# Score masks set by GpSimd after the exponentials, moved steps for the shared bank, and rows that carry their token's shares

### What does this kernel compute?

```
x = x + 0.5 * moe(layernorm(x))
x = x + attention(layernorm(x))
x = x + 0.5 * moe(layernorm(x))

moe(x):  xn = layernorm(x) * gamma + beta;  p = softmax(xn @ Wg.T)
         g1, g2 = the two largest p, each divided by (p1 + p2 + 1e-9)
         return x + g1 * expert1(xn) + g2 * expert2(xn)
expert:  gelu(xn @ W1 + b1) @ W2 + b2
attention: scores = (rope(q) . rope(k)) / sqrt(8), -inf where key > query; softmax(scores) @ v; @ wo
```

### What was edited?

1. `score` no longer adds the causal mask by two further matmuls of 128 columns. GpSimd puts zeros over the exponentials of later keys (`affine_select`, 2 x 128 numbers in each partition, every step), and `weigh` waits for that. GpSimd's other attention work is spread over the steps.
2. Small stages of the shared bank stand at other steps; the bank's order is now worked out by sorting those steps.
3. The rows that are sent to the experts hold the token's share and the second choice's exponential (132 numbers instead of 130). Each expert's result is multiplied by its share as it is copied out of PSUM (`take_y`), and `combine` only adds. The shares are needed before the rows are sent. GpSimd no longer combines two of the eight sequences.

```diff
-ROW = D + 2
+ROW = D + 4
-POOLED = (3, 6)
...
-KEYS_AT, QUERIES_AT = 0, (2, 6, 8, 10)
+ROTATED_AT = 20
+KEYS_AT, QUERIES_AT = 0, (2, 6, 15, 22)
 names = ("make_z", "turn_z", "logits", "choose", "rank", "number", "exp", "shares")
-    return dict(zip(names, (15, 18, 20, 21, 24, 25, 28, 30) if t < SEQS - 1 else (12, 14, 16, 17, 20, 21, 24, 30)))
-FIRST_KEYS_AT, FIRST_QUERIES_AT = 3, (4, 6, 14, 22)
+    return dict(zip(names, (15, 18, 23, 24, 26, 27, 26, 27) if t < SEQS - 1 else (12, 14, 16, 17, 20, 21, 19, 21)))
+FIRST_KEYS_AT, FIRST_QUERIES_AT = 3, (4, 6, 15, 22)
...
             def scatter(f, s, parts=...):
+                    pool.wait_ge(shares_ready, batch_of(f, s) + 1)
...
+            def hide_later_keys(t, k):
+                j, pair = k // 2 % TILES, k % 2
+                diagonal = probs[:, j % 2, 2 * pair:2 * pair + 2, 0:P]
+                pool.wait_ge(exp_done, STEPS * t + k + 1)
+                pool.affine_select(diagonal, diagonal, [[0, 2], [1, P]], ALU.is_ge, 0.0, base=0,
+                                   channel_multiplier=-1).then_inc(masked, 1)
...
             for t in range(SEQS):
-                if t + 2 < SEQS:
-                    norm_scale("a", t + 2)
-                if t > 0:
-                    norm_scale("z1", t - 1)
-                    res_scale(t - 1)
-                    make_res(t - 1)
-                if t + 2 < SEQS:
-                    rotate(t + 2)
-                if t > 0:
-                    scatter(1, t - 1)
+                sent_at = 29 if t < SEQS - 1 else 23
+                for k in range(STEPS):
+                    hide_later_keys(t, k)
+                    if k == 5 and t + 2 < SEQS:
+                        norm_scale("a", t + 2)
+                    if k == 12 and t > 0:
+                        norm_scale("z1", t - 1)
+                        res_scale(t - 1)
+                    if k == 17 and t > 0:
+                        make_res(t - 1)
+                    if k == ROTATED_AT and t + 2 < SEQS:
+                        rotate(t + 2)
+                    if t > 0 and 0 <= k - sent_at < TILES * CHOICES:
+                        scatter(1, t - 1, [k - sent_at])
+                    if t > 1 and 0 <= k + STEPS - 29 < TILES * CHOICES:
+                        scatter(1, t - 2, [k + STEPS - 29])
...
-            for s in POOLED:
-                results = got_of(1, s)
-                (GpSimd: results * share, X + results of choice 0, X + results of choice 1)
...
             def make_shares(n, f, seqs):
+                dve.tensor_copy(rows_of[:, :, :, D + 3], second...)
                 link(dve.tensor_reduce(total, of[:, :, 0:EXPERTS], AX_X, ALU.add))
                 link(dve.scalar_tensor_tensor(sum2, total, GATE_EPS, second, ALU.mult, ALU.add))
                 link(dve.tensor_scalar(sum2, sum2, 1.0, 2.0, ALU.add, ALU.mult))
-                link(dve.reciprocal(dst[:, :, 0], sum2))
-                dve.tensor_tensor(dst[:, :, 1], dst[:, :, 0], second, ALU.mult).then_inc(shares_ready, 1)
+                dve.reciprocal(rows_of[:, :, :, D + 2], sum2...).then_inc(shares_ready, 1)
...
             def combine(f, s):
-                for c in range(CHOICES):
-                    for i in range(TILES):
-                        ins = dve.scalar_tensor_tensor(X[:, s, i], got_of(f, s)[:, i, c], share[:, f, s, i, c:c + 1],
-                                                       X[:, s, i], ALU.mult, ALU.add)
+                link(dve.tensor_tensor(X[:, s], X[:, s], results[:, :, 0], ALU.add))
+                ins = dve.tensor_tensor(X[:, s], X[:, s], results[:, :, 1], ALU.add)
...
             def find_goes(J):
+                link(dve.scalar_tensor_tensor(part_of[:, J % IDS], k[:, :, D + 1], job_expert[:, f, j:j + 1],
+                                              k[:, :, D + 3], ALU.is_equal, ALU.max))
+                dve.tensor_tensor(part_of[:, J % IDS], part_of[:, J % IDS], k[:, :, D + 2], ALU.mult)
...
             def take_y(J):
-                dve.tensor_copy(yb[:, J % YB].rearrange("p i d -> p (i d)"), psum[:, YB_BANK]).then_inc(yb_ready, 1)
+                dve.tensor_tensor(yb[:, J % YB], psum[:, YB_BANK]..., part_of[:, J % IDS, :, None]
+                                  .broadcast_to([P, TILES, D]), ALU.mult).then_inc(yb_ready, 1)
...
             def score(t, k):
                 for i in range(2):
-                    mm(psum[:, bank + i, 0:n], kT[...], q2T[...], start=True, stop=False)
-                for i in range(2):
-                    ins = mm(psum[:, bank + i, 0:P], ident16[:], mask16[:, 1, 0], start=False, stop=True)
+                    ins = mm(psum[:, bank + i, 0:n], kT[...], q2T[...], start=True, stop=True)
             def weigh(t, tile):
-                pe.wait_ge(exp_done, STEPS * t + 2 * (tile + 1))
+                pe.wait_ge(masked, STEPS * t + 2 * (tile + 1))
```

More of the change, by code:

```diff
@@ L125, in misc_order @@
     order.append(("q2T0", 0))
-    order.extend([("kT", 1), ("qT0", 1), ("q2T1", 0), ("qT1", 1)])
     for t in range(SEQS):
         last, nxt, nx2 = t - 1, t + 1, t + 2
-        if t > 0:
[L130 to L143, removed]
+        keys_at, queries_at = (KEYS_AT, QUERIES_AT) if t else (FIRST_KEYS_AT, FIRST_QUERIES_AT)
+        when = routing_at(t)
+        uses = [(keys_at, "kT", nxt)] + [(queries_at[g], f"qT{g}", nxt) for g in range(GROUPS)]
+        uses += [(3, "uT3", last), (5, "q2T1", t), (7, "aT", last), (9, "y", last), (11, "uT0", t), (13, "q2T2", t),
+                 (14, "nT", nx2), (16, "qkv0", nx2), (17, "qkv1", nx2), (when["turn_z"], "zT", last), (19, "uT1", t),
+                 (21, "q2T3", t), (when["logits"], "logits", last), (when["rank"], "rank", last), (28, "uT2", t),
+                 (30, "q2T0", nxt)]
+        order.extend((name, s) for step, name, s in sorted(uses) if 0 <= s < SEQS)
     order.extend((name, SEQS - 1) for name in ("uT3", "aT", "y", "zT", "logits", "rank"))
@@ L215, in build @@
         pos = sb("pos", [P, 2, SEQS, TILES, CHOICES], I32)
-        share = sb("share", [P, 2, SEQS, TILES, CHOICES])
+        part_of = sb("part_of", [P, IDS, TILES])
         ts = sb("ts", [CANDIDATES, 28])
@@ L372, in z_of, with batch_of @@
             return z0[:, s] if f == 0 else z1[:, s % 2]
-        def combined_by(f, s):
-            return s + 1 if f == 0 else SEQS + len([r for r in range(s + 1) if r not in POOLED])
+        def batch_of(f, s):
+            return len(BATCHES) + s if f else [s in batch for batch in BATCHES].index(True)
         def stored_after(J, k):
@@ L547, in res_scale, with scatter @@
                 link(pool.tensor_tensor(k[:, s, 8], k[:, s, 6], k[:, s, 4], ALU.mult))
-            def scatter(f, s):
+            def scatter(f, s, parts=range(TILES * CHOICES)):
                 sent = scattered[0] if f == 0 else scattered[1 + s % 2]
[L552 to L556, removed]
-                for c in range(CHOICES):
-                    for i in range(TILES):
-                        pool.indirect_dma_start(
-                            xbuf[f], bass.IndirectOffsetOnAxis(ap=pos[:, f, s, i, c:c + 1], axis=0),
-                            z_of(f, s)[:, i], None).then_inc(sent, 16)
+                if parts[0] == 0:
+                    pool.wait_ge(pos_ready, f * SEQS + s + 1)
+                    pool.wait_ge(z_ready, f * SEQS + s + 1)
+                    pool.wait_ge(marked, f * SEQS + s + 1)
+                    pool.wait_ge(shares_ready, batch_of(f, s) + 1)
+                    if f == 1:
+                        pool.wait_ge(blanked[s], 16 * EXPERTS)
+                for part in parts:
+                    c, i = divmod(part, TILES)
+                    pool.indirect_dma_start(
+                        xbuf[f], bass.IndirectOffsetOnAxis(ap=pos[:, f, s, i, c:c + 1], axis=0),
+                        z_of(f, s)[:, i], None).then_inc(sent, 16)
+            def hide_later_keys(t, k):
[4 more added lines that the diff above has]
+                                   channel_multiplier=-1).then_inc(masked, 1)
             def return_rows(J):
@@ L849, in _ @@
                     front_take_z(s - 1)
+            exp_gates(0, BATCHES[0])
             front_take_z(4)
-            exp_gates(0, BATCHES[0])
-            for e in SPLITS[:4]:
+            exp_gates(1, BATCHES[1])
+            for e in SPLITS[:2]:
                 weights_hi(e)
-            exp_gates(1, BATCHES[1])
-            weights_hi(SPLITS[4])
             exp_gates(2, BATCHES[2])
+            for e in SPLITS[2:5]:
+                weights_hi(e)
             for s in range(5, SEQS):
@@ L896, in _ @@
                         copy_u(t, 0)
-                    if k == 12 and nx2 < SEQS:
+                    if k == 14 and nx2 < SEQS:
                         take("nT", nx2, (nT, misc()))
@@ L900, in _ @@
                         take_q2(t, 2)
-                    if k == 14 and nx2 < SEQS:
+                    if k == 16 and nx2 < SEQS:
                         take_qkv(nx2, 0)
-                    if k == 15 and nx2 < SEQS:
```

(30 more changed lines are left out.)

27 lines of the change are left out of this document (12 added, 15 removed).

### What does the profiler show before the change?

One profiled execution on the slowest core, in us unless ns is written; L12 is line 12 of the kernel. 1 busy time (PEld: TensorE's weight loads), 2 busy tenths in 40 slices (PEclk: granted clock), 3 DMA queues, 4 the chain that ended last, 5 costly groups with the idle time before them and its releaser, 6 DMA issues.

```text
span 1089.1 us, 15893 instructions
## 1 busy us (share of the span) xinstructions
PE 855.7 (79%) x5215; PEld 591.1 (54%) x5215; DVE 647.2 (59%) x1694; ACT 558.3 (51%) x995; POOL 426.7 (39%) x457
## 2 busy tenths in 40 slices
PE   4350699899878888888887887887889867999960
PEld 4350588677544455455554545454555545888850
DVE  5640477685675665655656745657464335777756
ACT  5144477567533255355364444553545636777740
POOL 5777466565620000132122301312112415776663
PEclk9999999899968899899899989999999989999995
DMA  6677267565189000010010000000000143777725
GB/s 181 165 264 198 97 236 235 188 220 180 49 294 379 13 20 1 1 39 1 8 33 1 21 1 1 21 1 6 16 1 21 29 148 122 240 235 247 251 72 202
DMA packets 53687, 120.84 MB, mean 111 GB/s; under 512 B 11243, under 2 KB 24448, under 8 KB 47078
## 3 DMA queue, kind: packets, MB, share of 16 engines
q1 hardware_dynamic: 37568, 100.25, 27.7%
q0 software_dynamic: 9984, 16.96, 4.9%
q10 hardware_dynamic: 6054, 2.63, 0.9%
HBM read 72.65 MB, written 50.79 MB: 113 GB/s over the span
## 4 chain that ended last, share of the span: by engine, by line
PE 57%; DVE 14%; issue 10%; POOL 8%; ACT 6%; DMA 3%; ACTq 1%; POOLq 0%; SPq 0%; DVEq 0%
PE psum L1369 9%; PE psum L1552 9%; PE psum L1576 8%; PE psum L1564 7%; POOL xbuf L559 5%; DVE negmax L1208 5%; PE psum L1554 3%; PE psum L1431 3%; PE psum L1433 3%; PE psum L1432 3%; PE psum L1567 2%; PE psum L1445 2%; PE psum L1446 2%; PE psum L1447 2%; POOL ybuf L568 2%
## 5 line engine op out<-in xcount | busy, mean ns | idle before, releaser
L1208 DVE TENSOR_REDUCE negmax<-psum 128x1 f32<-128x384 f32 (+3 forms) x352 | 214.0, 638 | 202.1 <-PE psum L1554 198.9
L762 ACT ACTIVATE probs<-psum 128x1024 f32<-128x1024 f32 (+3 forms) x256 | 177.3, 705 | 153.3 <-PE psum L1567 152.8
L568 POOL DMA_INDIRECT ybuf<-yb,goes x184 | 196.3, 1067 | 128.9 <-DVE yb L1118 76.2
L1552 PE MATMUL psum<-kT,qT 128*128 128x512 f32 (+1 forms) x352 | 165.6, 508 | 30.5 <-DVE negmax L1208 29.5
L1113 DVE TENSOR_TENSOR h_lo<-h,h_hi 128x512 fp32r<-128x512 f32 x184 | 126.8, 699 | 55.4 <-ACT h L784 53.6
L1564 PE MATMUL psum<-q2T,kT 128*128 128x256 f32 (+3 forms) x512 | 149.8, 378 | 4.3 <-ACT probs L762 3.4
L784 ACT ACTIVATE h<-psum,wr 128x512 f32<-128x512 f32 x172 | 118.1, 687 | 34.1 <-PE psum L1433 33.7
L559 POOL DMA_INDIRECT xbuf<-z,pos x64 | 63.3, 989 | 150.2 <-DVE pos L1019 133.0
L1576 PE MATMUL psum<-probs,v 128*32 128x512 f32 (+3 forms) x1024 | 107.3, 493 | 9.2 <-ACT yT L755 9.1
L1552 PEld LDWEIGHTS psum<-kT,qT 128*128 128x128 f32 x352 | 74.7, 212 | 40.8 <-DVE negmax L1208 39.6
L1554 PE MATMUL psum<-mask,ident 128*128 128x128 bf16 (+2 forms) x352 | 96.1, 273 | 0.0
(11 more groups left out here) (195 smaller groups left out, 1446.4 us busy)
## 6 DMA issues: line engine op xcount, KB each, us to landing
wr<-wsplit SPq DMA_DIRECT2D x43, 1026.5 KB, 5.5
xbuf<-blank SPq DMA_DIRECT2D x74, 260.0 KB, 4.9
xg<-xbuf SPq DMA_DIRECT2D x46, 260.0 KB, 5.0
got<-ybuf SPq DMA_DIRECT2D x10, 512.0 KB, 4.9
probs<-L_ffn_W SPq DMA_DIRECT2D x16, 256.0 KB, 6.6
wsplit<-wr SPq DMA_DIRECT2D x4, 1024.0 KB, 8.2
ybuf<-yb,goes POOLq DMA_INDIRECT x184
X<-L_attn_x SPq DMA_DIRECT2D x8, 256.0 KB, 4.9
```

The lines of the kernel that those rows point to most:

```text
L568: pool.indirect_dma_start(ybuf[f], bass.IndirectOffsetOnAxis(ap=goes[:, J % IDS, i:i + 1], axis=0), yb[:, J % YB, i], None, bounds_check=T ...
L762: act.activation(probs[:, j % 2, 2 * pair:2 * pair + 2, 0:n], psum[:, b:b + 2, 0:n], ACT.Exp, scale=SCALE).then_inc(exp_done, 1)
L1208: dve.tensor_reduce(negmax[:, tile, h0:h0 + len(heads)], src, AX_X, ALU.max, negate=True)\
L1552: mm(o, qT[:, g, tile * P:(tile + 1) * P], kT[:, s % 2, heads[0]:heads[-1] + 1, 0:cols], start=True, stop=False)
```

### How long did it take before?

| | before |
|---|---|
| time, median of 3 runs | 1086.33 us (1085.15 to 1089.27) |
| the profiled execution: its time, its span | 1091.31 us, 1089.1 us |
| PE busy (TensorE matmul) | 855.7 us, 79% |
| DVE busy (VectorE) | 647.2 us, 59% |
| ACT busy (ScalarE) | 558.3 us, 51% |
| POOL busy (GpSimd) | 426.7 us, 39% |
| 400 to 800 us of the span (inside attention): waits of PE on other engines | 63.3 us |
| mean granted TensorE clock | 0.927 |

### Faster or slower?

The kernel now needs 3.6% less time.

The kernel after the change takes 1048.95 us (median of 4 runs, 1046.14 to 1052.36) against 1087.8 us for the kernel before in the same comparison: a ratio of 0.9635, 95% interval 0.9581 to 0.9689, that is 3.7% or about 39 us less. The prediction was 1070 us with a range from 1050 to 1090.

A forecast was written before the change was run, and what follows sets the result against it. The prediction took TensorE to bound the kernel in attention. Its terms, 17 (mask matmuls) - 3 (late masks) + 7 (tail) - 3 (expert jobs) - 2 (front) = 16 us gained, gave 1070 us, range 1050 to 1090.

The forecast's parts named there:

- the moved stages as a cost: Attention: wider-spread stages of the shared bank turn some time freed by removed mask matmuls into waits; no separate size given.
- the matmuls taken away: Attention scores: removing all 512 mask matmuls, 2% of the chain or about 22 us, gains 17 us after some new waits.
- GpSimd's work in their place: Attention: GpSimd makes 256 masks, estimated 0.7 us each; a few late ones may hold `weigh`, 3 us lost.
- just fit a step: Attention, GpSimd: one mask and one indirect DMA, together near 1.9 us, fit a step of about 1.95 us.
- The end: Tail: seven sequences take two VectorE additions each, about 10.5 us; gains 8 us, counted as 7 for slower fetches.
- The expert jobs and the front: 46 expert jobs: extra VectorE work, 3 us lost; front: shares ahead of the scatters delay it, 2 us lost.
- The other side: Attention: GpSimd's late masks hold TensorE 0.2 us in 256 steps, 51 us, ending about 1118 us; chance of slower 0.14.

### Why was the prediction wrong?

**The main cause.** The moved small stages, which the prediction gave no gain at all, by themselves bring nearly all that the change gains in attention. With the moves alone, and every matmul of the kernel before kept, the time fell by 31 us (1087.56 to 1056.5 us, ratio 0.9719) and attention by 33.0 us, against 34.8 with the whole change; with only the turning of two query groups moved away from steps 8 and 10 the time fell by 19 us (1089.0 to 1070.26 us). The small stages share one PSUM bank, and TensorE works in order: a stage that follows at once upon one whose result VectorE has yet to take stops TensorE, and all that stands behind it (in one place of the trace for 1.91 us, until VectorE had added a projection to X). The trace of before had it in plain sight: TensorE waited 11.5 us for VectorE's addition to X, 6.8 us ahead of the logits behind VectorE's division, and 2.1 us until VectorE had taken the routing's logits out of the bank; with the moves alone these are gone, and idle time in attention is 20.3 us less (82.6 to 62.3). The other 13 us in attention came as shorter matmul time, with 24.8 us less at 1.2 GHz (89.9 to 65.1), some of which may be chance, as the traced execution of the kernel before had a low clock (0.927 over the whole span, where the median of 13 others was 0.933). That the waits for X were a cost is shown by the kernel that moved just these two groups; how the rest divides among the other moved stages was not run.

**Step that failed: the moved stages as a cost.** The prediction read the new step numbers as stages that are "spread wider", which would turn some of the time freed by the masks into waits, and its sum has no term for a gain by them. The runs showed a gain of 31 us in that place. It read the chain's shares by line and not the waits of TensorE. In those, from 320 to 840 us of the kernel before, the bank's users made more idle time (38.7 us: 11.5, 9.4, 8.9, 6.8 and 2.1) than VectorE's row maxima did (26.3 us).

**The masks: the matmuls taken away were to gain 17 us, and GpSimd's work in their place to lose 3.** Taken alone this was right in sum: with the masks on GpSimd, GpSimd's other work spread to make room for them, and all else as before, the time fell by 15 us (1087.56 to 1072.35 us). Its terms were less so, and that they meet is in part luck. A mask takes 0.43 us and not 0.7, and leaving the masks out altogether gave the same 1072.94 us, so GpSimd's part cost nothing measurable there. That mask and DMA "just fit a step" rested on steps of 1.95 us and sequences of about 62 us, but attention's 562.8 us for 8 sequences of 32 steps are 70 us and 2.2 us. The 17 us were read off the mask matmuls' share of the chain; without masks 30.8 us of matmul time went, and 13.4 us of idle time came. As part of the whole the term is not there: with moved stages and shares but the mask matmuls back, the time was 1050.71 us (ratio to before 0.9668, 0.9634 to 0.9702), with the whole change on the same chip 1049.62 us (0.9643, 0.9614 to 0.9673). In attention 18 us of matmul time went, 22.4 us of idle time came, and TensorE ran at 1.2 GHz for 101.6 instead of 62.6 us.

**The gains do not add.** Alone, the moves gave 31 us, the masks 15 and the shares 0.5; together the change gave 39 us, or 37 in a later comparison. What the moves and the masks are worth depends on which comes first. The moves alone gave 31 us and the moves with the masks 29, so masks added to moves are worth nothing that can be measured, and moves added to masks are worth 14 us (ratios to before 0.9854 and 0.9724, the difference uncertain by 7 us). The shares, added to both, gave 8.6 us (1058.26 us without them, 1049.62 us with them). The masks with the shares but without the moves were not run.

**The end, where 7 us were to be gained.** Right: from the last returned row to the end 27.8 us became 20.0 us, for the reason given. VectorE's multiply-adds had been slowed by GpSimd beside them (14.48 us for what takes 6.9 us), and two additions of 0.69 us a sequence took their place.

**The expert jobs and the front, where 5 us were to be lost.** Near for the parts that the traces show: with the shares in the rows alone the second mixture took 3.0 us longer and front and first mixture 0.4 us less; in the whole change the front and first mixture took 2.2 us longer and the second mixture 1.7 us less. So no loss is firm beyond a few us. With the shares alone the time was 1087.02 against 1087.56 us (ratio 0.9943 to 1.0029), while taking the shares out of the whole change cost 8.6 us. Of the gain at the end the kernel with the shares alone lost 3.7 us in the second mixture and attention by its trace, and its span was 4.4 us shorter, which its interval allows. The two intervals, a loss of 3 to a gain of 6 us alone and a gain of 4 to 14 us as part of the whole, overlap, so whether the shares are worth more behind the other parts is not settled.

**The other side.** The prediction's way to a slower kernel, 51 us of TensorE standing behind late masks, did not come: in the whole change TensorE waited 4.8 us for masks from 320 to 840 us.

### What carries over to other kernels?

Before pricing a change by the instructions it removes, list what the bounding engine waits for, and look at each wait for the instruction that merely stands ahead of the others. Moving a small stage by a few steps, so that a shared buffer's last user is done, can be worth more than removing hundreds of matmuls (here 19 us for two query groups and 15 us for 512 mask matmuls), and these may come back as waits and a slower clock. Where two causes hold the same engine, their gains overlap; run each part alone and each pair before dividing the credit. Equal idle time in two traces is no sign that waits did not change.

### What did the runs show of the hardware?

TensorE's granted clock moved with its idle time. In attention it stood at 1.2 instead of 2.4 GHz for 89.9 us before, 69.4 with two query groups moved, 65.1 with all moves, but 103.8 with the mask matmuls left out, 126.5 with the masks on GpSimd at the old steps, and 91.1 and 101.6 in two executions with everything. With the moved stages and shares but the mask matmuls it was 62.9 and 62.6 us in two executions. Thus the traces without the mask matmuls had longer slow stretches and those with fewer waits shorter ones, though no wait of TensorE for another engine was longer than 4.0 us from 320 to 835 us in any of these kernels. The Trainium skill ("TensorE: Matmul & The Clock Gate", section "A second HAM failure mode: psum-queue depth-cycling") describes, of another kernel, frequent short idle times between groups of matmuls as a cause of the clock going up and down; by that rule, these traces agree.

One trace of each kernel is not enough to tell a small effect on the clock, as the mean clock of the whole span varies between executions. For the mask matmuls the ranges are apart: with moved stages and shares 0.936 to 0.946 in six executions with the mask matmuls and 0.920 to 0.928 in six with the masks on GpSimd. For the moves alone they overlap: 0.920 to 0.945 before and 0.933 to 0.941 after.

GpSimd's `affine_select` over 2 x 128 f32 numbers in each of 128 partitions took 0.41 us in the median (0.96 us at most), a little over half of the 0.73 us that its multiply of two inputs over 320 numbers took in the same kernel. In the kernel before, that multiply took 0.97 us in the mean.
